# A two-layer graph kernel: its opening rewritten around zero matmuls, high parts cast by GpSimd, one mask moved, and its ending split

## The chip, the cores and the metric

The kernel runs on one core of a Trainium2 chip. A core has TensorE (PE in the rows) for matmuls, VectorE (DVE), ScalarE (ACT) and GpSimd (POOL) for elementwise work, and SyncE (SP), which here only issues DMAs. The metric is the device time of one execution in microseconds (us).

## The reference, cut to what matters

```python
# x: (8, 2048, 128); adj: (2048, 2048), zero where there is no edge
h = maximum(layernorm(x), 0)
x1 = einsum('bnf,nw->bwf', h, adj);  x2 = 2 * einsum('bnf,nw->bwf', x1, adj) - h   # used for both A1 and A2
x = x + relu(concat([h, x1, x2, x1, x2]) @ Theta1 + bias)                          # layer 0
h = maximum(layernorm(x), 0) @ w
e = leaky_relu(h @ a_src [:, :, None] + h @ a_dst [:, None, :], 0.2)
x = x + softmax(where(adj > 0, e, -inf)) @ h                                       # layer 1, per batch
```

## The kernel before, in words

**Layer 0** needs two products of the transposed adjacency with 2048 x 1024 matrices. Each is computed with Strassen's scheme on 1024 x 1024 blocks, seven block products in place of eight, so there are 14 products, numbered 0 to 13. A product runs in 16 chunks: a chunk is one 128 x 512 piece of the adjacency (or of a sum of its blocks) as four stationary tiles. Numbers are kept exact to more than one pass: the piece (`a_raw`) is split into a high part `a_hi` (a cast, function `high`, ScalarE) and a low part `a_lo` (a subtraction, `low`, VectorE), and the moving factor likewise (`parts`, by `high_part` and `low_part`). TensorE takes high x high, high x low and low x high, which makes 12 matmuls of 512 columns a chunk (lines 1281 to 1283).

**Slots.** Every engine's program is written as one loop over slots `s`; slot s is the one in which TensorE takes chunk s. Each engine takes its steps in program order and waits on semaphores. The high part of chunk s+3 is cast in slot s, once chunk s-1 has given its buffer free (a ring of four).

**Jobs.** During products 0 and 1 (slots 0 to 31) the slots also hold 32 jobs. Job j loads a row block of x (`load_x`), takes its statistics (`stats_a`: `bst`, `mv` on VectorE), `deviation` (`sd`, ScalarE), `norms` (`rstd`, `nmr`, VectorE), `normalise` (`h`, ScalarE), the transposes to `ht` (TensorE line 1202, copy by `copy_ht`), the split of `ht` (`high_h`, a cast on GpSimd to `h_hi`; `low_h` on VectorE), and `project_a`: eight matmul records with `t_cat` (line 1213), which start when `z0_staged` of the job before is set, then twelve with `h_hi` and `h_lo` (lines 1220 to 1222), which need `ht_lo_ready`. The results leave by `keep_z2`, `stage_z1` (ScalarE) and `stage_z0` (VectorE), and two of them are stored by `store_z` on GpSimd's queue.

**GpSimd** also makes the sums of adjacency blocks (`make_sum`, line 585), closes result tiles by adding a stored `z` (`close`, line 595: eight in slots 24 to 27 and 32 to 35, then from slot 106 to 129 one a slot, each after SyncE's `load_z`, which itself waits for the close two before), and makes the mask `adj > 0` in bf16 (`make_mask`, line 578). A mask piece is made in slot s for chunk s+5. SyncE then issues, in its turn for chunk c: the transpose of mask c-3 (line 443), the store of mask c-5 (line 451), the load of chunk c, and a `load_z`. So while masks are made, the load of chunk c stands behind mask c-3. In product 9, `residual(v)` on VectorE waits for the close of tile 32+v, and layer 1's first transposes wait for the statistics that follow it.

**Layer 1** runs eight batches of 256 matmuls with an fp32 weight matrix `wt`, built by VectorE in groups of four rows; at a batch's end `divide` (ScalarE, line 860) and `add` (VectorE, line 1048) write the result, and the last one is stored by SyncE in three pieces (line 556). `layer1_wide` is a second block for inputs whose scores span too far; here it is entered, makes an identity matrix on GpSimd, reads a flag and ends.

## Time and profile before

| | us |
|---|---|
| median of 3 runs | 1237.22 (1235.92 to 1238.5) |
| profiled execution, its own time | 1237.42 |
| its span | 1235.7 |
| TensorE busy in the span | 1211.0 (98%) |
| VectorE, ScalarE, GpSimd busy | 932.4, 465.6, 400.4 |

The span is the traced part of the execution; 1.72 us of its time lie around it. TensorE is busy nearly throughout, so the time changes only where TensorE waits, where its work takes longer, or at the two ends.

### The profile page before, as it was taken

The page shows a single profiled execution, that of the slowest core. Times are in us where ns is not written, and L with a number is a line of the kernel's source. Part 1 is how long each engine was busy: PE and PEld are TensorE (multiplying, and loading weights), DVE is VectorE, ACT ScalarE, POOL GpSimd, SP SyncE. Part 2 cuts the span into 40 slices and gives each one's busy share as a digit, 9 for nine tenths or more (in the row PEclk, how much of TensorE's full clock was granted, in tenths as well). Part 3 has the DMA queues.
Part 4 walks back from the last instruction along what each step waited for, and adds up shares of the span by engine and source line. Part 5 has one row for each costly group of instructions (what it writes and reads, how often), then busy time and mean ns, then how long its engine had stood idle before and what let it go on. Part 6 is the DMA issues. An engine that isn't in the chain of part 4 may idle for free. (4 is left out here: it accounts for less than half of the span.)

```text
span 1235.7 us, 21727 instructions
## 1 busy us (share of the span) xinstructions
PE 1211.0 (98%) x7944; PEld 1096.6 (89%) x7944; DVE 932.4 (75%) x1540; ACT 465.6 (38%) x1031; POOL 400.4 (32%) x411
## 2 busy tenths in 40 slices
PE   5999999999999999999999999999999999999997
PEld 4899888888888888888888889999999999999997
DVE  6767788977666667967698979977777777777773
ACT  6878763332332352662356774330101010111201
POOL 4652257655455596334134444110000000000000
PEclk9999999999999999999999999999999999999999
DMA  8995568989998789859768998413213140404011
GB/s 207 249 241 194 205 221 291 311 265 177 298 306 280 222 204 227 281 163 257 185 194 306 308 327 294 132 53 107 85 53 105 32 136 0 136 0 136 0 35 34
DMA packets 216772, 224.26 MB, mean 181 GB/s; under 512 B 79793, under 2 KB 148305, under 8 KB 215665
## 3 DMA queue, kind: packets, MB, share of 16 engines
q1 hardware_dynamic: 204416, 182.04, 52.3%
q0 software_dynamic: 12272, 41.18, 8.8%
q8 instruction: 44, 0.72, 0.2%
q14 instruction: 40, 0.32, 0.1%
HBM read 147.39 MB, written 67.39 MB: 174 GB/s over the span
## 5 line engine op out<-in xcount | busy, mean ns | idle before, releaser
L1300 PE MATMUL ps<-g,wt 128*128 128x129 f32 (+1 forms) x4096 | 463.8, 276 | 0.0
L1300 PEld LDWEIGHTS ps<-g,wt 128*128 128x128 f32 x4096 | 461.2, 192 | 1.5 <-issue 0.2
L1281 PE MATMUL ps<-parts,a_hi 128*128 128x512 f32 x896 | 354.2, 395 | 0.7 <-DVE w_ext L1140 0.4
L1283 PE MATMUL ps<-parts,a_lo 128*128 128x512 f32 x896 | 349.2, 390 | 0.0
L1282 PE MATMUL ps<-parts,a_hi 128*128 128x512 f32 x896 | 349.0, 390 | 0.0
L880 DVE TENSOR_TENSOR a_lo<-a_raw,a_hi 128x512 fp32r<-128x512 f32 x224 | 191.8, 857 | 124.5 <-ACT a_hi L695 123.6
L695 ACT ACTIVATE a_hi<-a_raw 128x512 fp32r<-128x512 f32 x224 | 141.0, 630 | 284.9 <-PE ps L1283 278.4
L1283 PEld LDWEIGHTS ps<-parts,a_lo 128*128 128x128 f32 x896 | 168.2, 188 | 35.9
L1281 PEld LDWEIGHTS ps<-parts,a_hi 128*128 128x128 f32 x896 | 168.4, 188 | 34.1 <-DVE blocks L938 0.9
L1282 PEld LDWEIGHTS ps<-parts,a_hi 128*128 128x128 f32 x896 | 168.5, 188 | 31.8
L1035 DVE SCALAR_TENSOR_TENSOR wt<-a_raw,rq,mt 128x2048 f32<-128x2048 f32 x64 | 149.3, 2349 | 44.2 <-PE ps L1300 44.2
L1035 DVE SCALAR_TENSOR_TENSOR wt<-s_b,rq,mt 128x2048 f32<-128x2048 f32 x64 | 149.3, 2346 | 29.8 <-PE ps L1300 29.7
L893 DVE TENSOR_TENSOR parts<-blocks,parts 128x512 fp32r<-128x512 f32 x112 | 96.7, 863 | 27.6 <-ACT parts L758 27.6
L595 POOL TENSOR_TENSOR blocks<-blocks,zin 128x512 f32<-128x512 f32 x64 | 90.9, 1421 | 75.4 <-DVE blocks L933 33.9
L716 ACT ACTIVATE h<-xt,nmr,rstd 128x128 f32<-128x128 f32 x256 | 105.3, 487 | 21.9 <-DVE nmr L962 21.6
L585 POOL TENSOR_TENSOR a_raw<-a_raw,xt 128x512 f32<-128x512 f32 x64 | 91.2, 1426 | 65.6 <-DMA xt<-sum_scratch 37.0
L860 ACT ACTIVATE scaled<-ps,rden 128x128 f32<-128x128 f32 x128 | 33.9, 415 | 183.0 <-DVE rden L1057 183.0
L643 POOL DMA_DIRECT2D out<-x_t x7 | 8.2, 1176 | 285.5 <-DVE x_t L1067 238.0
L578 POOL TENSOR_SCALAR mask<-a_raw 128x512 bf16<-128x512 f32 x48 | 77.8, 1623 | 30.7 <-DMA a_raw<-in_adj 30.2
L758 ACT ACTIVATE parts<-blocks 128x512 fp32r<-128x512 f32 x112 | 69.5, 621 | 0.3 <-DVE blocks L905 0.3
L785 ACT ACTIVATE rq<-g,dm 128x16 f32<-128x16 f32 x8 | 2.6, 323 | 171.5 <-DVE dm L1012 171.5
L944 DVE BATCH_NORM_STATS2 bst<-xt 128x6 f32<-128x128 f32 x256 | 55.6, 279 | 5.6 <-DMA xt<-in_x 4.5
(103 smaller groups left out, 1022.8 us busy)
## 6 DMA issues: line engine op xcount, KB each, us to landing
a_raw<-in_adj SPq DMA_DIRECT2D x160, 256.0 KB, 4.1
xt<-in_x SPq DMA_DIRECT2D x64, 256.0 KB, 4.0
z_scratch<-z_st POOLq DMA_DIRECT2D x64, 256.0 KB, 3.6
zin<-z_scratch SPq DMA_DIRECT2D x64, 256.0 KB, 3.7
sum_scratch<-a_raw SPq DMA_DIRECT2D x64, 256.0 KB, 4.1
a_raw<-sum_scratch SPq DMA_DIRECT2D x64, 256.0 KB, 4.3
xt<-in_adj SPq DMA_DIRECT2D x48, 256.0 KB, 4.6
g<-g_scratch SPq DMA_DIRECT2D x8, 1040.0 KB, 7.6
```

Of the source, the lines that this page charges most:

```text
L578: nc.gpsimd.tensor_scalar(mask[:, q, :], a, 0.0, None, ALU.is_gt).then_inc(mask_ready, 1)
L585: nc.gpsimd.tensor_tensor(a_raw[:, c % RAW_RING, :], a_raw[:, c % RAW_RING, :], second[:, q, :], ALU.add if n == 5 else ALU.subtract).then ...
L595: nc.gpsimd.tensor_tensor(tile, tile, zin[:, s, :], ALU.add).then_inc(closed, 1)
L695: nc.scalar.activation(a_hi[:, q].rearrange("p k c -> p (k c)"), a_raw[:, c % RAW_RING, :], ACT.Copy).then_inc(hi_ready, 1)
L716: done = nc.scalar.activation(h[:, j % 2, D * b:D * (b + 1)], xt[:, s, b, :], ACT.Relu, bias=nmr[:, s, b:b + 1], scale=rstd[:, s, b:b + 1])
L880: nc.vector.tensor_tensor(a_lo[:, q].rearrange("p k c -> p (k c)"), a_raw[:, c % RAW_RING, :], a_hi[:, q].rearrange("p k c -> p (k c)").bi ...
L893: nc.vector.tensor_tensor(parts[:, k, 1, :], factor_tile(n, k), parts[:, k, 0, :].bitcast(F32), ALU.subtract).then_inc(part_ready, 1)
L1035: nc.vector.scalar_tensor_tensor(wt[:, u, :], s_b[e], rq[:, e, 0, bass.ds(jj * NW + u, 1)], mt[:, jj * NW + u, :], ALU.max, ALU.mult).then ...
L1281: nc.tensor.matmul(acc(n, m), a_hi[:, q, mm, :], hi, start=k == 0, stop=False)
L1282: nc.tensor.matmul(acc(n, m), a_hi[:, q, mm, :], lo, start=False, stop=False)
L1283: last = nc.tensor.matmul(acc(n, m), a_lo[:, q, mm, :], hi, start=False, stop=k == TILES - 1)
L1300: last = nc.tensor.matmul(ps[:, t // PER, col:col + GC], wt[:, u, P * t:P * (t + 1)], g[e][:, jj * NW + u, 0:GC], start=opens, stop=True, ...
```

## The change

It has four parts. **The opening** (slots below 1) is written out by hand for each engine in place of the loop. TensorE begins with 14 matmuls on zeros (`WARM`), then takes jobs 0 to 2 and chunk 0 in an order of its own. The identity matrix is built by VectorE from ramps instead of by GpSimd, SyncE's first loads are reordered, the bias has a semaphore of its own, and the two small steps with layer 1's weights (`w_ext`), once in slots 29 to 31, stand in the opening. In the loop, `stage_z0` stands first in VectorE's slot, `copy_ht` and the `z` copies first in ScalarE's, and `load_x` first in SyncE's. **The high parts** of all 32 chunks of products 0 and 1 are cast by GpSimd (`pool_high`; the list is all of them). **The mask** of block (0, 0) is made in product 7 and no longer in product 0. **The ending**: the last two rows of the last group run bank by bank, an `add` follows one bank sooner, the result is stored in four pieces, and the wait for these stores moves into the second block, which has no identity matrix to make any more.

```diff
-MASKS = {0: 0, 4: 1, 8: 2, 10: 3}
-MASK_BLOCK = ((0, 0), (1, 1), (0, 1), (1, 0))
+MASKS = {4: 0, 7: 1, 8: 2, 10: 3}
+MASK_BLOCK = ((1, 1), (0, 0), (0, 1), (1, 0))
+CAST_BY_POOL = [c for c in range(2 * CHUNKS) if c < 3 or c >= 3]
+WARM = 14
+LAST_STORES = ((0, 2), (2, 4), (4, 5), (5, 6))
...
-            for j in range(4):
-                load_x(j)
-                if j == 2:
-                    sp.dma_start(th[:, :, :], theta.rearrange("(m f) o -> f m o", f=D)).then_inc(theta_in, DMA)
-                    sp.dma_start(bias_b[:, :], bias.partition_broadcast(P)).then_inc(theta_in, DMA)
-            for c in range(Q):
-                load_chunk(c)
+            load_x(0)
+            sp.dma_start(th[:, :, :], theta.rearrange("(m f) o -> f m o", f=D)).then_inc(theta_in, DMA)
+            load_x(1)
+            load_chunk(0)
...
         @block.gpsimd
         def _(pool):
-            nc.gpsimd.memset(ident[:, :], 0.0).then_inc(ident_ready, 1)
-            pool.wait_ge(ident_ready, 1)
-            nc.gpsimd.affine_select(out=ident[:, :], in_=ident[:, :], compare_op=ALU.not_equal, fill=1.0,
-                                    base=0, pattern=[[-1, P]], channel_multiplier=1).then_inc(ident_ready, 1)
...
+            def pool_high(c):
+
+                pool.wait_ge(a_in[c % RAW_RING], (c // RAW_RING + 1) * DMA)
+                if c >= Q:
+                    pool.wait_ge(chunk_used, c - Q + 1)
+                nc.gpsimd.tensor_copy(a_hi[:, c % Q].rearrange("p k c -> p (k c)"),
+                                      a_raw[:, c % RAW_RING, :]).then_inc(pool_hi, 1)
+
...
+            for s in range(1, LAST + NT):
                 for j in range(JOBS):
                     if project_slot(j) == s:
                         high_h(j)
                 for j in range(JOBS):
                     if project_slot(j) == s - 2:
                         store_z(j)
+                if s + 3 in CAST_BY_POOL:
+                    pool_high(s + 3)
                 if 0 <= s + 5 < LAST and (s + 5) // CHUNKS in MASKS:
                     make_mask(s + 5)
...
+            stats_a(0)
+            norms(0)
+            stats_a(1)
+            sum_thetas()
+            norms(1)
+            low_h(0)
+            stats_a(2)
+            low(0)
+            stage_z0(0)
...
+            pe.wait_ge(zeros_ready, 1)
+            for _ in range(WARM):
+                nc.tensor.matmul(ps[:, PS_W, 0:P], zeros[:, 0:P], zeros[:, 0:P], start=True, stop=True)
+            pe.wait_ge(ident_ready, 5)
+            transposes(0, PS_T)
+            project_a(0)
+            transposes(1, PS_T)
+            pe.wait_ge(w_in, 3 * DMA)
+            nc.tensor.transpose(ps[:, PS_W, 0:D], w_ext[:, 0:D], ident[:, :]).then_inc(w_done, 1)
+            project_a(1)
+            pe.wait_ge(set_up, 8)
+            nc.tensor.matmul(ps[:, PS_W, 0:2], w_t, a_cols, start=True, stop=True).then_inc(w_done, 1)
+            transposes(2, PS_T)
+            chunk(0)
+            project_a(2)
+            transposes(3, PS_T)
...
+            def bank_by_bank(b, e, slots):
+
+                for u in slots:
+                    pe.wait_ge(w_ready, b * NT + (NG - 1) * NW + (u + 1))
+                for t in range(NT):
+                    col = GC * (t % PER)
+                    for u in slots:
...
+                sp.wait_ge(part_stored, len(LAST_STORES) * DMA)
...
-            pe.wait_ge(ident_made, 2)
             where_wide(pe, batch)
```

```order
L561 MEMSET ident 128x128
L563 ISA [waits ident_ready]
L563 AFFINE_SELECT ident<-ident 128x128
L578 TENSOR_SCALAR mask<-a_raw 128x512 [waits a_in0]
L578 TENSOR_SCALAR mask<-a_raw 128x512 [waits a_in1]
L578 TENSOR_SCALAR mask<-a_raw 128x512 [waits a_in2]
L602 CAST h_hi<-ht 128x512 [waits ht_ready]
```

The same place after the change:

```order
L659 MEMSET scaled 128x512
L616 CAST h_hi<-ht 128x512 [waits ht_ready]
L608 CAST a_hi<-a_raw 128x512 [waits a_in0]
L608 CAST a_hi<-a_raw 128x512 [waits a_in1]
L616 CAST h_hi<-ht 128x512 [waits ht_ready]
```

The `ISA` row and the first three masks are gone from here, and the casts of `a_hi` have come in. GpSimd's program around slot 24, where the first `close` stands (`blocks<-blocks,zin`), before:

```order
L602 CAST h_hi<-ht 128x512 [waits projected,ht_ready]
L609 DMA z_scratch<-z_st 128x512 [waits z1_staged]
L611 DMA z_scratch<-z_st 128x512 [waits z0_staged]
L595 TENSOR_TENSOR blocks<-blocks,zin 128x512 [waits z_in0,added]
L602 CAST h_hi<-ht 128x512 [waits projected,ht_ready]
```

and after:

```order
L616 CAST h_hi<-ht 128x512 [waits projected,ht_ready]
L623 DMA z_scratch<-z_st 128x512 [waits z1_staged]
L625 DMA z_scratch<-z_st 128x512 [waits z0_staged]
L608 CAST a_hi<-a_raw 128x512 [waits chunk_used,a_in3]
L601 ISA
L601 TENSOR_TENSOR blocks<-blocks,zin 128x512 [waits z_in0,added]
L616 CAST h_hi<-ht 128x512 [waits projected,ht_ready]
```

The `ISA` row of the opening now stands ahead of the first `close`, between `high_h` of job 26 and `high_h` of job 27, and a cast of `a_hi` has come in ahead of it.

## Rows read from the trace of the kernel before

**Rows 1.** The page, part 1: busy us (share of the span) and instructions.

```profile
span 1235.7 us, 21727 instructions
PE 1211.0 (98%) x7944; PEld 1096.6 (89%) x7944; DVE 932.4 (75%) x1540; ACT 465.6 (38%) x1031; POOL 400.4 (32%) x411
```

**Rows 2.** Opening in order of time: start, length, instruction, [idle before <- who ended it].

```profile
4.03 0.87 DVE L944 BATCH_NORM_STATS2 bst<-xt 128x6 f32<-128x128 f32 x4 [2.90 <-DMA xt<-in_x]
6.78 1.65 ACT L716 ACTIVATE h<-xt,nmr,rstd 128x128 f32<-128x128 f32 x4 [1.14 <-DVE nmr L962]
9.97 0.28 POOL L563 TENSOR_SCALAR_AFFINE_SELECT ident<-ident 128x128 f32<-128x128 f32 x1 [8.90 <-issue]
10.31 1.11 PE L1202 MATMUL ps<-ident,h 128*128 128x128 f32 x4 [10.31 <-POOL ident L563]
14.18 1.12 PE L1202 MATMUL ps<-ident,h 128*128 128x128 f32 x4 [2.76 <-DVE t_lo L1131]
15.09 1.91 PE L1213 MATMUL ps<-t_cat,ht 128*128 128x128 f32 x8
...
24.52 0.40 PE L1281 MATMUL ps<-parts,a_hi 128*128 128x512 f32 x1
...
28.17 1.13 PE L1213 MATMUL ps<-t_cat,ht 128*128 128x128 f32 x8 [0.30 <-DVE z_st L972]
...
30.57 0.40 PE L1281 MATMUL ps<-parts,a_hi 128*128 128x512 f32 x1
```

**Rows 3.** Slot 24 in order of time, and GpSimd's other first library call.

```profile
155.91 0.61 POOL L602 CAST h_hi<-ht 128x512 fp32r<-128x512 f32 x1 [3.84 <-ACT ht L725]
156.99 0.54 POOL L611 DMA_DIRECT2D z_scratch<-z_st  x1
157.22 0.40 PE L1281 MATMUL ps<-parts,a_hi 128*128 128x512 f32 x1
163.23 0.40 PE L1281 MATMUL ps<-parts,a_hi 128*128 128x512 f32 x1
167.23 0.36 PE L1220 MATMUL ps<-t_hi,h_hi 128*128 128x256 f32 x1
...
783.28 0.71 POOL L638 PARTITION_ALL_REDUCE dm<-dm  x1 [11.07 <-issue]
```

**Rows 4.** TensorE's waits: who waited for whom, total us, times, longest.

```profile
PE ps L1213 <- DVE z_st L972: 1.5, 4, 0.8
PE ps L1281 <- DVE w_ext L1140: 0.4, 1, 0.4
```

**Rows 5.** Slots 106 to 141 in order of time.

```profile
400.25 2.99 POOL L595 TENSOR_TENSOR blocks<-blocks,zin 128x512 f32<-128x512 f32 x2
...
444.00 1.49 POOL L578 TENSOR_SCALAR mask<-a_raw 128x512 bf16<-128x512 f32 x1 [0.81 <-DMA a_raw<-in_adj]
...
463.23 1.68 POOL L578 TENSOR_SCALAR mask<-a_raw 128x512 bf16<-128x512 f32 x1 [0.26 <-DMA a_raw<-in_adj]
...
481.42 1.29 POOL L595 TENSOR_TENSOR blocks<-blocks,zin 128x512 f32<-128x512 f32 x1 [1.05 <-DVE blocks L927]
...
489.98 1.81 DVE L985 SCALAR_TENSOR_TENSOR xt<-blocks,xt 128x512 f32<-128x512 f32 x1
...
494.61 1.65 ACT L716 ACTIVATE h<-xt,nmr,rstd 128x128 f32<-128x128 f32 x4
...
497.57 0.60 PE L1202 MATMUL ps<-ident,h 128*128 128x128 f32 x4
```

**Rows 6.** The ending in order of time.

```profile
1219.83 8.20 PE L1300 MATMUL ps<-g,wt 128*128 128x129 f32 x72
1225.51 4.23 ACT L860 ACTIVATE scaled<-ps,rden 128x128 f32<-128x128 f32 x16 [52.03 <-DVE rden L1057]
1233.44 0.20 POOL L1448 MEMSET ident_wide<- 128x128 f32 x1 [56.16 <-POOLq L179]
1233.79 0.29 POOL L1450 TENSOR_SCALAR_AFFINE_SELECT ident_wide<-ident_wide 128x128 f32<-128x128 f32 x1 [0.15 <-POOL ident_wide L1448]
```

More of the change, by code:

```diff
@@ L643, in store @@
                 pool.dma_start(out_v[b], x1[e]).then_inc(stored[e], DMA)
-            for s in range(-5, LAST + NT):
+            nc.gpsimd.memset(zeros, 0.0).then_inc(zeros_ready, 1)
+            high_h(0)
+            pool_high(0)
+            pool_high(1)
+            high_h(1)
+            pool_high(2)
+            high_h(2)
+            store_z(0)
+            pool_high(3)
+            for s in range(1, LAST + NT):
                 for j in range(JOBS):
@@ L799, in _ @@
             nc.scalar.activation(eps_root[:, :], eps_t[:, :], ACT.Sqrt)
[L801 to L807 removed]
+            deviation(0)
+            normalise(0)
+            deviation(1)
+            copy_ht(0, PS_T)
+            normalise(1)
+            deviation(2)
+            keep_z2(0)
+            copy_ht(1, PS_T)
+            high_part(0, 0)
+            stage_z1(0)
+            normalise(2)
+            deviation(3)
+            copy_ht(2, PS_T)
+            keep_z2(1)
+            stage_z1(1)
+            high_part(0, 1)
+            normalise(3)
+            deviation(4)
+            normalise(4)
+            deviation(5)
+            for s in range(1, LAST + NT):
                 for j in range(JOBS):
@@ L814, in _ @@
                         stage_z1(j)
+                if s < LAST - 3 and s + 3 not in CAST_BY_POOL:
+                    high(s + 3)
+                for n in (0, 7):
+                    for m in range(TILES):
+                        if done_slot(n, m) == s:
+                            copy_product(n, m)
                 for k in range(TILES):
@@ L968, in stage_z0 @@
                 dve.wait_ge(projected, j + 1)
+                if j == 0:
+                    dve.wait_ge(bias_in, DMA)
                 if j >= 2:
@@ L1105, in _ @@
                         low_h(j)
-                for j in range(JOBS):
-                    if project_slot(j) == s - 1:
-                        stage_z0(j)
+                if s < LAST - 3:
+                    low(s + 3)
                 for n in range(PRODUCTS):
```

198 lines of the change are left out of this document (112 added, 86 removed).

## The prediction

> **What bounds the kernel now.** I read the page's first part, then TensorE's list of waits, then the rows in order of time at the places that the change touches. The page shows TensorE busy 1211.0 of 1235.7 us [rows 1]: 24.7 us are all that it waits. So edits that only unload another engine are worth what they take from those waits, and an edit that makes TensorE wait anew costs in full, because its later work cannot be sped up to catch it up.
>
 The data were ready sooner: the first normalised block was made from 6.78 to 8.43. Then 2.76 us pass until the summed thetas are there. And TensorE works at the lower of its two clocks (1.2 GHz) at first: the eight records of `project_a` take 1.91 us at 15.09 and 1.13 us at 28.17, the four transposes 1.11 us at 10.31 and 0.60 us at 497.57 [rows 2, 5]. Chunk 0 starts at 24.52 and chunk 1 at 30.57.
>
> **The opening, worked out.** The work from the first transposes to chunk 1 is the same in both kernels: four sets of transposes, three projections, one chunk. At the higher clock (2.4 GHz) that is 4 x 0.45 to 0.60, 3 x 2.4 (28.17 to 30.57, one projection) and 2.7 (what is left of the 6.05 us from 24.52 to 30.57 after a projection, a set of transposes and the 0.30 us wait): some 12 us. The start: x lands by 4.03 as before, four statistics and aggregates take 1.2 us, the standard deviation 0.3 and `norms` 0.3, and they no longer stand behind job 1's; so `h` runs from about 6.0 to 7.7 and the first transposes follow at about 8.0, when the zeros' matmuls end (14 of 128 columns at the lower clock; the 1.91 us hold four such, two records each, so 0.48 us each, 6.7 us from 1.3 on). VectorE's identity is some 15 tiny instructions, 2 to 3 us, hidden before x lands at 4.03; were they twice as long, they would push everything by up to 2 us. Without any wait chunk 1 would start at 8 + 12 = 20, 10.6 us sooner. But the written order has waits: `ht` copy, cast and subtraction take 0.6, 0.6 and 0.7 us before each projection's second part, `norms(1)` stands behind the six theta instructions (some 2 us), `stage_z1(0)` behind two other copies, `deviation(3)` behind a wait for the `w` steps. Following these step by step puts chunk 0 at about 17, chunk 1 at 22.8, and costs another 1.6 us ahead of chunk 2, because VectorE takes three sets of statistics in a row there. I take **-6.3 us**. The ends are -10.6 (no waits) and -2.5 (only the earlier first transpose counts).
>
> **The code load, moved.** GpSimd's first library instruction is now the first `close`, and its `ISA` row stands behind `pool_high(27)` and ahead of `high_h(27)`. In slot 24 of the old trace, GpSimd ends its two stores at 157.53, 0.3 us after chunk 24 starts [rows 3]. Add the cast of `a_hi` (0.6 us, the length of the `h_hi` cast), the load and the close (1.3): with 8.90 us the load ends 9.8 us after chunk 24's start, the close at 11.1, `high_h(27)` at 11.7, `low_h(27)` at 12.5. TensorE wants the last one 4.0 us after chunk 25's start (163.23 to 167.23), and chunk 25 starts 5.5 us after chunk 24, so at 9.5. It waits **+3.0 us**; with the 11.07 us that the other first library call took at 783.28 [rows 3], +5.2. Two slots on, the late store of `z` is just in time. What stands behind the load on GpSimd is `high_h(27)`, `store_z(25)` and `pool_high(28)`; only the first has no slot to spare. The Trainium skill, GPSIMD Engine Reference, section Instruction dispatch, puts the load ahead of a first call at about 6 us. By that figure TensorE would wait 0.1 us here, and the sum would be 2.9 us lower. Rows 2 and 3 hold 8.90 and 11.07 us for whole idle stretches, and the sum goes by the first.
>
> **High parts by GpSimd; small waits.** 32 casts of 0.6 us leave ScalarE and enter GpSimd, in slots of 5.5 us in which GpSimd then holds a cast, a cast and two DMA issues (2.3 us): hidden, and each has three slots until TensorE needs it. Were that cover gone, a slot would lose 0.6 us, 19 us in all; nothing in the rows points to it. TensorE waited four times for `stage_z0`, 1.5 us, and 0.4 us for the weights' step [rows 4]; both are moved out of the way. The last slots of the old stretch were also longer than 5.5 us. I take **-1.8 us**, between 0 and -2.5.
>
> **The mask in product 7.** In product 0 it cost TensorE nothing, so removing it there gains nothing. In product 7 it meets the closes, one a slot from 106 to 129. Masks are made ahead by five, so slots 107 to 129 hold a mask and a close each: product 7's and, as before, product 8's first seven. Where both already stand together, six pairs take 444.00 to 463.23, 3.2 us each [rows 5], while TensorE's slot is 2.72 us. From 401.7 (slot 107, the second close of the first row) the old GpSimd reached slot 130 at 463.23, after 61.5 us. With 23 pairs of 2.79 us (1.49 and 1.30, nobody in the way) it would take 64.2, with 3.2 us 73.7; since VectorE has only one subtraction a slot in much of product 7, I take 3.1: 71.3, so it arrives 9.8 us late. It does not recover: the load of chunk c waits behind mask c-3, and the seven masks from 463.23 to 481.42 took 2.6 us each, TensorE's own pace. What is late next is close 32 (ended 482.7), which `residual(0)` read at 489.98: 7.3 us of cover; the `h` after it ended at 496.26 and its transposes came at 497.57: 1.3 more [rows 5]. So TensorE waits 9.8 - 8.6 = **+1.2 us**. The ends: 0 at 2.9 us a pair and less, +3.6 at 3.2, +7 at 3.35. SyncE gets a transpose and a store more a slot, in the same places as in the stretch that gave the 3.2 us.
>
> **The ending.** TensorE ended at 1228.03 and ScalarE's 16 copies at 1229.74 (0.26 us each) [rows 6]. Bank by bank, four of six banks are copied while TensorE works, and only four tiles are left: ScalarE ends at about 1228.9, 0.8 us sooner. The identity matrix behind the stores' landing (1233.44 to 1234.08) is gone, 0.6 us. **-1.4 us**, between -0.5 and -3, since the flag's reading may now hide behind the landing too.
>
> **The sum.** -6.3 + 3.0 - 1.8 + 1.2 - 1.4 = -5.3 us. The profiled execution took 1237.42, so 1232.1; it lies 0.2 us above the median shown, so the change against that is -5.1 us, 0.4%.
>
> **The rivals.** (a) *Slower: GpSimd's pairs of mask and close take 3.5 us each.* For it speaks that they wait for one another's data (the close for `load_z`, which SyncE issues behind two mask DMAs) and that single pairs in the old stretch came near it; against, the mean of six. Then GpSimd is 19 us late, TensorE waits 10.4, and the time is 1232.1 - 1.2 + 10.4 = 1241.3. It decides from 3.44 us a pair on. (b) *TensorE drops back to 1.2 GHz in the opening's waits.* For: it has five waits of 0.3 to 1 us there; against: it kept the higher clock across waits of 0.30 and 0.80 us before. The two projections and transposes would take twice as long, +4: 1236.1. (c) *The opening is bound by its loads.* The old fourth x landed by 10.65 only [rows 2], and chunk loads now go ahead of it; if job 3 holds TensorE, the gain of the opening is 3 us: 1235.4. (d) *The code load and the mask are both hidden*, the load by being short or because VectorE has time to catch up, the masks at 2.9 us a pair: 1232.1 - 3.0 - 1.2 = 1227.9. (e) *The high parts by GpSimd don't help at all*, since ScalarE was not waited for: the third term is then nearer to 0.5, 1233.4, within the forecast.
>
> **How the numbers follow.** Forecast as summed, each term within its ends: 0.57; (a) 0.08; (b) 0.09; (c) 0.09; (d) 0.17. 0.2% is 2.5 us, about what a measurement of this kernel can tell from no change. Faster by more needs less than 1234.7: the forecast nearly whole (0.55), (d), and a little of (b) and (c): 0.75. Slower by more needs over 1239.7: (a) and a little else, 0.08. The rest, 0.17, is the same. The range reaches to (d) and over (b): 1227.2 to 1236.8.
>
> **What the changed profile would show.** TensorE busy with zeros from about 1.3, the first transposes near 8, chunk 0 near 17, chunk 1 near 23. One GpSimd idle stretch "issue" of some 9 us ahead of the first close and, on TensorE, a wait of 3 us ahead of the `h_hi` matmuls of slot 25. GpSimd's pairs in product 7 at about 3.1 us, close 32 about 10 us later in relation to chunk 136, and a wait of 1 to 2 us ahead of layer 1's first transposes. No GpSimd instruction at the end. It would be wrong if the opening's waits are longer than followed here, or if masks and closes hinder each other more than in the six pairs.

## The result and the profile after

The changed kernel is slower: 1248.41 us, median of 6 runs (1243.94 to 1250.97), against 1237.73 us (1235.92 to 1239.51) for the kernel before. The ratio is 1.0087, with a 95% interval of 1.0076 to 1.0098. The forecast was 1232.1, so it was off by 16 us, and in sign. The profiled execution took 1250.31 us, its span 1248.6, 12.9 more than before.

The page of the changed kernel, part 1, as in [rows 1]:

```profile
span 1248.6 us, 21796 instructions
PE 1219.5 (98%) x7972; PEld 1102.4 (88%) x7972; DVE 934.5 (75%) x1553; ACT 451.3 (36%) x999; POOL 420.6 (34%) x440
```

TensorE is idle for 29.1 us in place of 24.7, and busy for 8.5 us more. Of that, 4.88 us are the 28 small records on zeros that came in, in a time when TensorE had nothing else to do (below, at 1.43). The other 3.6 us come from the same matmuls as before, so on balance these ran slower. What TensorE waits for now, as in [rows 4] (who waited for whom, total us, times, longest):

```profile
PE ps L1288 <- ACT h L742: 9.1, 2, 7.9
PE ps L1371 <- ACT blocks L727: 3.5, 2, 1.8
PE ps L1299 <- DVE z_st L1037: 3.2, 2, 2.6
PE ps L1311 <- DVE h_lo L935: 2.6, 5, 0.6
PE ps L1371 <- DVE blocks L975: 1.5, 1, 1.5
PE ps L1399 <- POOL scaled L659: 1.4, 1, 1.4
PE ps L1371 <- DVE a_lo L928: 0.7, 2, 0.5
```

The large ones are layer 1's first transposes (7.9 us for the normalised block), accumulator banks that ScalarE and VectorE hold (3.5 and 1.5), and one late `z_st` (2.6). In order of time on TensorE, as in [rows 2], [rows 3], [rows 5] and [rows 6]:

```profile
1.43 4.88 PE L1399 MATMUL ps<-scaled 128*128 128x128 f32 x28 [1.43 <-POOL scaled L659]
7.54 0.63 PE L1288 MATMUL ps<-ident,h 128*128 128x128 f32 x4 [1.22 <-ACT h L742]
8.86 1.16 PE L1299 MATMUL ps<-t_cat,ht 128*128 128x128 f32 x8 [0.69 <-ACT ht L751]
...
17.36 0.47 PE L1371 MATMUL ps<-parts,a_hi 128*128 128x512 f32 x1
...
65.19 0.47 PE L1371 MATMUL ps<-parts,a_hi 128*128 128x512 f32 x1 [1.76 <-ACT blocks L727]
...
157.02 0.47 PE L1371 MATMUL ps<-parts,a_hi 128*128 128x512 f32 x1 [1.47 <-DVE blocks L975]
...
167.39 0.39 PE L1311 MATMUL ps<-t_hi,h_hi 128*128 128x256 f32 x1 [0.55 <-DVE h_lo L935]
...
174.92 1.74 PE L1299 MATMUL ps<-t_cat,ht 128*128 128x128 f32 x8 [2.65 <-DVE z_st L1037]
...
510.65 1.11 PE L1288 MATMUL ps<-ident,h 128*128 128x128 f32 x4 [7.90 <-ACT h L742]
511.42 0.78 PE L1371 MATMUL ps<-parts,a_hi 128*128 128x512 f32 x1
...
1236.72 7.31 PE L1460 MATMUL ps<-g,wt 128*128 128x129 f32 x64
```

I laid the starts of the chunks in both traces beside each other. The table is this difference at the places where it changes (start after minus start before, us).

| chunk | before | after | difference | forecast of the step since the last row | measured |
|---|---|---|---|---|---|
| 4 | 47.09 | 41.24 | -5.85 | -6.3 | -5.85 |
| 24 | 157.22 | 157.02 | -0.20 | 0 | +5.65 |
| 33 | 201.08 | 204.50 | +3.42 | +3.0 - 1.8 | +3.62 |
| 128 | 459.48 | 462.90 | +3.42 | 0 | 0 |
| 144 | 504.72 | 520.63 | +15.91 | +1.2 | +12.49 |
| end of span | 1235.7 | 1248.6 | +12.9 | -1.4 | -3.0 |

So the opening did what was forecast, and three later stretches took it back more than three times over. Single executions differ in such a table too: the profile of before_ending, whose opening is that of the kernel before, is 1.3 us later from chunk 1 on.

**Product 8 (chunks 128 to 143).** Close 32, `residual(0)` and layer 1's first transposes stand in slots 136, 138 and 141, so still in product 8, and not in product 9 as said above of the residual. In order of time: the first mask of product 7's pairs, the 24th, close 32, and what VectorE, GpSimd and ScalarE do behind it:

```profile
405.20 1.92 POOL L584 TENSOR_SCALAR mask<-a_raw 128x512 bf16<-128x512 f32 x1
...
481.29 3.90 POOL L584 TENSOR_SCALAR mask<-a_raw 128x512 bf16<-128x512 f32 x2
...
498.79 1.60 POOL L601 TENSOR_TENSOR blocks<-blocks,zin 128x512 f32<-128x512 f32 x1
502.43 1.78 DVE L1050 SCALAR_TENSOR_TENSOR xt<-blocks,xt 128x512 f32<-128x512 f32 x1 [3.18 <-DMA xt<-in_x]
...
505.52 3.37 POOL L601 TENSOR_TENSOR blocks<-blocks,zin 128x512 f32<-128x512 f32 x2
506.02 1.75 DVE L941 TENSOR_TENSOR parts<-blocks,parts 128x512 fp32r<-128x512 f32 x1
507.89 1.02 DVE L1025 SCALAR_TENSOR_TENSOR nmr<-mv,rstd 128x4 f32<-128x4 f32 x1
508.95 1.65 ACT L742 ACTIVATE h<-xt,nmr,rstd 128x128 f32<-128x128 f32 x4 [2.05 <-DVE nmr L1025]
```

The 23 pairs of mask and close took 76.1 us (405.20 to 481.29), 3.31 us each. Close 32 ended at 500.39, `residual(0)` waited 2.0 us more for its x, and the transposes came 8.2 us after that (7.6 before, 1.3 of it slack). In that chain stand two steps of VectorE that run while GpSimd, late, still makes closes: `parts` took 1.75 us and the tiny `nmr` 1.02. The same two took 0.68 and 0.17 in the trace of before, where no close ran beside them (the second and third row here; the first is the first mask of its pairs, which matters further down):

```profile
439.89 1.93 POOL L578 TENSOR_SCALAR mask<-a_raw 128x512 bf16<-128x512 f32 x1
...
493.61 0.68 DVE L893 TENSOR_TENSOR parts<-blocks,parts 128x512 fp32r<-128x512 f32 x1
494.41 0.17 DVE L962 SCALAR_TENSOR_TENSOR nmr<-mv,rstd 128x4 f32<-128x4 f32 x1
```

That is 1.9 us, all that the chain is longer by. The Trainium skill, SBUF — State Buffer, section SBUF: two separate sides, says that VectorE's two-input operations and GpSimd share a pair of ports which the first to start holds for its whole instruction; the rows agree, with 1.1 and 0.85 us more beside two closes of 3.37. The clock that the throttle granted, by windows (length, busy time of PE, PEld, DVE, ACT, POOL, then the share of full speed, DMA share, GB/s):

```profile
508.00:510.00 2.00, 0.00 (x0) 0.00 (x0) 2.00 (x3) 1.05 (x3) 1.46 (x2) 0.50 0.91 232
510.00:512.00 2.00, 1.35 (x6) 1.26 (x7) 1.93 (x11) 1.64 (x4) 0.54 (x1) 0.50 0.97 202
...
516.00:518.00 2.00, 2.00 (x13) 1.76 (x12) 1.02 (x7) 0.89 (x2) 0.14 (x1) 0.85 1.06 346
```

During the wait the clock fell to 0.50, the lower of its two levels (1.2 GHz), and stayed there until about 517. The 12 matmuls of chunk 142 come 0.43 us apart instead of 0.23: chunk 142 alone lost 2.4 us (the difference goes from 13.50 to 15.90), the transposes 0.5. So the 12.5 us are 7.9 of this wait, 2.9 of slow work behind it, and some 1.6 that was lost bit by bit between chunks 132 and 140 (0.24 and 0.47 of it are waits for `a_lo`).

**Slot 24.** GpSimd there, as in [rows 3]:

```profile
164.78 1.27 POOL L601 TENSOR_TENSOR blocks<-blocks,zin 128x512 f32<-128x512 f32 x1 [8.61 <-issue]
```

The code load came where it was expected, with 8.61 us. TensorE waited only 0.55 at `h_lo` in slot 25 but 2.65 in slot 26, for `stage_z0` (above, at 174.92), and behind that second wait it was at the lower clock again (the eight records took 1.74 us where 1.06 is usual). VectorE ahead of that `stage_z0`:

```profile
168.53 1.77 DVE L928 TENSOR_TENSOR a_lo<-a_raw,a_hi 128x512 fp32r<-128x512 f32 x1 [1.19 <-POOL a_hi L608]
171.24 1.76 DVE L953 TENSOR_TENSOR blocks<-blocks 128x512 f32<-128x512 f32 x1
174.11 0.66 DVE L1037 TENSOR_TENSOR z_st<-ps,bias_b 128x512 f32<-128x512 f32 x1
```

The subtraction `low(28)` waited 1.19 us for `pool_high(28)`, a cast that GpSimd made late, behind the load. From 168.53 on VectorE was not idle until `stage_z0` began, and three two-input steps on the way took 1.77, 1.09 and 1.76 us, where 0.68 is usual.

**Banks (chunks 8, 16, 24).** ScalarE ahead of chunk 8:

```profile
63.47 0.60 ACT L758 ACTIVATE blocks<-ps 128x512 f32<-128x512 f32 x1 [1.72 <-PE ps L1313]
64.44 2.08 ACT L727 ACTIVATE blocks<-ps 128x512 f32<-128x512 f32 x4
```

Chunk 8 begins a new row of result tiles and needs the banks of the last one. Their copies (`copy_product`, line 727) now stand behind `keep_z2` (line 758) and `stage_z1`, which wait for the projection's last matmul (L1313). So the copies start only after the projection is over, and TensorE waits 1.76 us for the first. At chunk 24 VectorE's `add_product` (L975) stands behind `stage_z0` in the same way.

### The profile page after: what moved, and what is told of

Same layout as the page of the kernel before. It is cut to its first block, busy times and chain, and to the rows that moved or that the text cites. A ratio compares the mean times of both kernels' runs of the same rounds, so it can differ in the third digit from the quotient of the medians.

```text
span 1248.6 us, 21796 instructions
## 1 busy us (share of the span) xinstructions
PE 1219.5 (98%) x7972; PEld 1102.4 (88%) x7972; DVE 934.5 (75%) x1553; ACT 451.3 (36%) x999; POOL 420.6 (34%) x440
## 4 chain that ended last, share of the span: by engine, by line
PE 82%; DMA 6%; POOL 4%; DVE 3%; issue 2%; SPq 2%; ACT 1%; DVEq 0%; POOLq 0%; ACTq 0%
PE ps L1390 36%; PE ps L1371 12%; PE ps L1373 12%; PE ps L1372 12%; PE ps L1324 2%; DMA a_raw<-in_adj 2%; PE ps L1288 2%; PE ps L1299 2%; DMA xt<-sum_scratch 2%; POOL mask L584 2%; POOL blocks L601 1%; PE ps L1311 1%; PE ps L1312 1%; PE ps L1313 1%; DMA sum_scratch<-a_raw 1%
## 5 line engine op out<-in xcount | busy, mean ns | idle before, releaser
L1390 PE MATMUL ps<-g,wt 128*128 128x129 f32 (+1 forms) x4032 | 456.7, 276 | 0.0
L1390 PEld LDWEIGHTS ps<-g,wt 128*128 128x128 f32 x4032 | 454.0, 192 | 1.5 <-issue 0.2
L721 ACT ACTIVATE a_hi<-a_raw 128x512 fp32r<-128x512 f32 x192 | 121.1, 631 | 288.7 <-PE ps L1373 248.1
L941 DVE TENSOR_TENSOR parts<-blocks,parts 128x512 fp32r<-128x512 f32 x112 | 99.9, 892 | 19.9 <-ACT parts L784 19.8
```

What stands on the lines that cost most here:

```text
L721: nc.scalar.activation(a_hi[:, q].rearrange("p k c -> p (k c)"), a_raw[:, c % RAW_RING, :], ACT.Copy).then_inc(hi_ready, 1)
L941: nc.vector.tensor_tensor(parts[:, k, 1, :], factor_tile(n, k), parts[:, k, 0, :].bitcast(F32), ALU.subtract).then_inc(part_ready, 1)
L1390: last = nc.tensor.matmul(ps[:, t // PER, col:col + GC], wt[:, u, P * t:P * (t + 1)], g[e][:, jj * NW + u, 0:GC], start=opens, stop=True, ...
```

## The experiments

Unless said otherwise an edit is made to the changed kernel, and the ratio is to the kernel before. "Loss to chunk 144" is the growth of the difference to the kernel before between chunks 128 and 144 (12.5 in the changed kernel), and "the wait" TensorE's wait ahead of layer 1's first transposes (7.90 there).

**mask_in_0.** The mask goes back to product 0, with its first five pieces in GpSimd's opening.

```diff
-MASKS = {4: 0, 7: 1, 8: 2, 10: 3}
-MASK_BLOCK = ((1, 1), (0, 0), (0, 1), (1, 0))
+MASKS = {0: 0, 4: 1, 8: 2, 10: 3}
+MASK_BLOCK = ((0, 0), (1, 1), (0, 1), (1, 0))
...
             pool_high(1)
+            make_mask(0)
             high_h(1)
```

> The changed kernel with the mask of block (0, 0) back in product 0 (the first five pieces written into GpSimd's opening). Theory: the 12.5 us that TensorE loses between chunks 128 and 144 come from the masks that share slots 107 to 122 with the closes; without them the loss is what it was, so 1248.4 - 12.5 = 1236, give or take 1.5, the closes take 2.4 us each again and no transposes wait. Rival 1: the loss came from the late code load or the casts on GpSimd, which shifted something that meets in product 8: then the time stays above 1244. Rival 2: the masks now hold up GpSimd's casts in product 0: then a new loss of 2 us or more appears between chunks 0 and 16.

1242.52 us (1241.77 to 1242.83), ratio 1.0038 [1.0024, 1.0052]. The loss to chunk 144 is gone (0.0), and so is the wait. But the opening gave its gain back: chunk 1 starts at 31.89. GpSimd in this kernel's opening shows why:

```profile
19.15 1.53 POOL L584 TENSOR_SCALAR mask<-a_raw 128x512 bf16<-128x512 f32 x1 [7.63 <-issue]
20.66 0.60 POOL L616 CAST h_hi<-ht 128x512 fp32r<-128x512 f32 x1
```

A mask is an instruction that needs its code loaded, and I had put the first one ahead of `high_h(1)`: TensorE waited 7.3 us for `h_lo`. So the new opening's gain depends on where such a load stands in it. That part of the run is my edit's fault, not the mask's.

**before_mask_7.** The kernel before with only the two lines of masks changed.

> The kernel before with only the mask moved from product 0 to product 7. Theory: the mask costs 12 us by itself, whatever the opening and the high parts do: 1237.5 + 12 = 1249.5. Rival: alone it costs as little as 1 to 4 us (1238.5 to 1241.5), and the rest needs the other parts of the change.

1244.47 us (1243.25 to 1247.04), ratio 1.0062 [1.004, 1.0083]. The difference is -2.5 us from the opening to chunk 128 (no masks ahead of `h_hi` there), and then 8.9 is lost to chunk 144, with a wait of 7.2 us and the lower clock behind it. So this edit alone makes the kernel slower, and the loss needs nothing of the new opening, though it is 8.9 here and not the 12 that I expected. The -2.5 us is one execution's; it is more than the 1.3 us by which the opening of before_ending differs with no edit to it.

**masks_1_4_7_10.** Product 7 keeps its masks, and product 8's go to product 1.

```diff
-MASKS = {4: 0, 7: 1, 8: 2, 10: 3}
-MASK_BLOCK = ((1, 1), (0, 0), (0, 1), (1, 0))
+MASKS = {1: 0, 4: 1, 7: 2, 10: 3}
+MASK_BLOCK = ((0, 1), (1, 1), (0, 0), (1, 0))
```

> The changed kernel with block (0, 1)'s mask in product 1 in place of product 8, so that product 7's masks still meet the closes in slots 107 to 122, but none are made in slots 123 to 138. Theory: GpSimd falls some 9 us behind by slot 122, catches up a little in the closes alone, and no chunk load or x load stands behind a mask when product 9 is opened: the loss of 9 to 12 us between chunks 128 and 144 goes whole or nearly, at most 1 us is left. Product 1's masks trigger the code load in slot 11 in place of 24, and cost 3 to 6 us there as it did in slot 24. In all about 1238. Rival: sharing with the closes by itself is what costs: then 4 us or more remain between chunks 128 and 144, and the time is over 1242.

1235.66 us (1235.37 to 1239.0, 10 runs), ratio 0.9986 [0.9976, 0.9995]. No wait, and a loss of 0.0. GpSimd behind product 7:

```profile
472.05 1.47 POOL L601 TENSOR_TENSOR blocks<-blocks,zin 128x512 f32<-128x512 f32 x1 [0.87 <-DMA zin<-z_scratch]
482.67 2.54 POOL L601 TENSOR_TENSOR blocks<-blocks,zin 128x512 f32<-128x512 f32 x2 [9.15 <-DVE blocks L975]
```

Without product 8's masks GpSimd makes up what it is late, and is 9.15 us early at close 32. So masks in product 7 are not what costs; masks in 7 with masks in 8 right behind them are. Not all of the gain on the changed kernel is the masks': the code load moved too, to slot 11 (7.07 us). From chunk 24 to 33 the difference now falls by 1.5 us, where it grew by 3.6, and from chunk 8 to 16 it grows by 4.6, where it grew by 2.0.

**load_x_first, half_mask_7, sync_order, sync_order_half_mask.** Four runs on why the pairs are slow and the chain behind them long. The first issues `load_x` for the residual ahead of all else in SyncE's turn:

```diff
+                for v in range(JOBS):
+                    if x_slot(v) == c - 7:
+                        load_x(JOBS + v)
...
-                for v in range(JOBS):
-                    if x_slot(v) == c - 7:
-                        load_x(JOBS + v)
```

> The changed kernel with layer 1's loads of x ahead of the mask transpose, the mask store and the chunk load in SyncE's turn. In the changed kernel VectorE's first residual waited last for x (3.18 us, to 502.43), 2 us after close 32 had ended at 500.39. Theory: both are late because they stand behind masks, so the load that comes some 2 us sooner moves the first residual by at most 2 us, and of the loss of 12.5 us between chunks 128 and 144 some 10 stay: 1246. Rival: x is what holds TensorE, the closes are not: then the loss falls by 5 us or more, to 1243 or less.

1246.09 us (1245.71 to 1246.76), ratio 1.0065 [1.0049, 1.0082]; loss 7.3, wait 4.35. `residual(0)` now started right behind close 32, 0.03 us after it:

```profile
500.66 0.69 DVE L1050 SCALAR_TENSOR_TENSOR xt<-blocks,xt 128x512 f32<-128x512 f32 x1 [1.18 <-POOL blocks L601]
```

And the transposes came 6.5 us behind it and not 8.2: in this profile the step on x took 0.69 us for 1.78, and `nmr` 0.36 for 1.02. The second makes only 32 of 512 columns of product 7's masks:

```diff
-                nc.gpsimd.tensor_scalar(mask[:, q, :], a, 0.0, None, ALU.is_gt).then_inc(mask_ready, 1)
+                if n == 7:
+                    nc.gpsimd.tensor_scalar(mask[:, q, 0:32], a[:, 0:32], 0.0, None, ALU.is_gt).then_inc(mask_ready, 1)
+                    return
+                nc.gpsimd.tensor_scalar(mask[:, q, :], a, 0.0, None, ALU.is_gt).then_inc(mask_ready, 1)
```

> The changed kernel in which GpSimd makes only 32 of the 512 columns of each mask piece of product 7 (that part of the mask is left out, so the output of layer 1 is not the reference's); SyncE's transposes, stores and loads are all there. Theory: GpSimd's own time for mask and close makes it late, so the loss between chunks 128 and 144 (9 to 12.5 us) falls to under 1 and the time to 1238 or less. Rival: SyncE's queue and the mask DMAs make the closes late; then 6 us or more of it stay.

1243.17 us (1242.47 to 1245.5), ratio 1.0044 [1.003, 1.0058]; loss 5.7, wait 3.85. GpSimd in product 7 of this kernel:

```profile
443.32 0.29 POOL L585 TENSOR_SCALAR mask<-a_raw 128x32 bf16<-128x32 f32 x1 [0.81 <-DMA a_raw<-in_adj]
444.09 1.28 POOL L604 TENSOR_TENSOR blocks<-blocks,zin 128x512 f32<-128x512 f32 x1 [0.48 <-DMA zin<-z_scratch]
446.28 0.39 POOL L585 TENSOR_SCALAR mask<-a_raw 128x32 bf16<-128x32 f32 x1 [0.91 <-DMA a_raw<-in_adj]
```

A pair is 1.6 us of work here and still takes 3.0 us (443.32 to 446.28). GpSimd now waits for both loads. So the pace of these pairs is only in part GpSimd's time; my expectation of a loss under 1 us fell. One candidate for the rest is the ring of loads: chunk c's load stands behind mask c-3's transpose in SyncE's turn. The third run turns that order round, the loads ahead of the masks' transpose and store:

```diff
-                if 0 <= c - 3 < LAST and (c - 3) // CHUNKS in MASKS:
-                    turn_mask(c - 3)
-                if 0 <= c - 5 < LAST and (c - 5) // CHUNKS in MASKS:
-                    store_mask(c - 5)
...
+                if 0 <= c - 3 < LAST and (c - 3) // CHUNKS in MASKS:
+                    turn_mask(c - 3)
+                if 0 <= c - 5 < LAST and (c - 5) // CHUNKS in MASKS:
+                    store_mask(c - 5)
```

> The changed kernel with SyncE's turn in another order: chunk load, z load and x load first, then the mask's transpose and store. Theory 1 (SyncE's order costs most): the load of chunk c no longer stands behind mask c-3, so GpSimd can catch up in the masks of product 8, and x no longer waits behind them: the loss between chunks 128 and 144 falls from 9 to 12.5 us to under 3, and the time to 1240. Theory 2 (GpSimd's time for mask and close costs most): the pairs stay at 3.3 us, close 32 stays over 10 us late, and 6 us or more of the loss stay.

1247.06 us (1244.06 to 1247.59), ratio 1.0074 [1.0057, 1.009]. The profiled execution was the fastest of the four; in it the pairs took 3.23 us, the loss was 5.8 and the wait 4.2. The median is only 1.3 us under that of the changed kernel and the intervals of the ratios overlap, so the profile shows the best that this order does. The fourth has both edits:

> The same with 32 of 512 columns of product 7's masks made (that part of the mask is left out). If SyncE's order and GpSimd's time are the whole cause, nothing is lost between chunks 128 and 144, and the pairs of mask and close take 2.7 us or less in place of 3.02. If 3 us or more are lost, it is the DMA traffic of the masks itself.

One run, 1243.02 us; pairs of 3.05 us, loss 4.2, wait 2.52. Its clock around the transposes behind that wait:

```profile
504.00:506.00 2.00, 1.40 (x6) 1.30 (x7) 1.93 (x11) 1.59 (x4) 0.54 (x1) 0.57 1.02 274
```

Neither edit removes the loss, nor do both. This table takes the four runs apart along the chain (from the rows of GpSimd, VectorE and TensorE of each profile; a delay is against TensorE, that is less the difference at chunk 128):

| kernel | pair (product 7's sixteen, product 8's seven) | close 32 late by | close 32 to residual | residual to transposes | the wait |
|---|---|---|---|---|---|
| changed | 3.31 (3.25, 3.44) | 14.3 | 2.0 | 8.2 | 7.90 |
| load_x_first | 3.24 (3.24, 3.27) | 12.8 | 0.0 | 6.5 | 4.35 |
| half_mask_7 | 3.11 (3.02, 3.33) | 8.4 | 2.3 | 8.3 | 3.85 |
| sync_order | 3.23 (3.19, 3.32) | 8.9 | 2.0 | 8.3 | 4.20 |
| both | 3.05 (2.93, 3.32) | 7.3 | 1.7 | 8.5 | 2.52 |

Each row is one execution, and these differ: in copy_first, one_zero_matmul, load_code_early and scalar_highs, whose masks, closes and loads stand as in the changed kernel, close 32 was 10.8, 11.4, 13.6 and 14.2 us late and the wait was 6.4, 7.1, 8.5 and 8.5 us. So sync_order's 8.9 is 2 to 5 us better, and load_x_first's 12.8 no better.

The cover, with everything behind it on time, is 8.6 us. With both edits close 32 is inside it; what TensorE waits for then is the x, late in every kernel but load_x_first, and the long way from the residual on, with GpSimd's closes beside it. The pairs' pace and the residual's own path are two causes that add up: half_mask_7 makes the first smaller, and load_x_first takes x out of the second. Both edits leave product 8's masks whole. Against TensorE's 2.72 us a slot, its seven whole pairs at 3.32 give 4.2 us of delay, and the sixteen cut ones at 2.93 give 3.4: more of what is left comes from pairs that the edit did not touch. Why even the cut ones take 2.93 is open; the traffic of the masks' DMAs is a candidate that no run here takes away in product 7.

**copy_first.** ScalarE's copies of the banks go ahead of the `z` copies again.

```diff
+                for n in (0, 7):
+                    for m in range(TILES):
+                        if done_slot(n, m) == s:
+                            copy_product(n, m)
                 for j in range(JOBS):
                     if project_slot(j) == s - 1:
                         keep_z2(j)
                         stage_z1(j)
```

> The changed kernel with ScalarE's copies of product 0's finished tiles put ahead of the copies of the projection's results in the slot. Theory: TensorE's waits of 1.76 us at chunks 8 and 16 come only from that order (the copies that free the accumulator banks stand behind a step that waits for the projection TensorE has just to make), so both waits go and chunk 24 starts 3.5 to 4.5 us sooner; the time falls by as much, to 1244.5. Rival: the banks are late in any order, since the high parts' move to GpSimd or VectorE's order holds ScalarE up: then the waits stay or turn into waits for the ht copy, and the time stays within 1 us.

1243.64 us (1243.02 to 1244.24), ratio 1.0051 [1.0034, 1.0069]. The waits at chunks 8 and 16 are gone: the difference is -5.51 at chunk 4 and -5.51 at chunk 16, where it had gone from -5.85 to -1.92. The loss to chunk 144 stays (9.0).

**load_code_early.** A tiny two-input addition on GpSimd right behind the memset of the zeros, so that the code is loaded while nothing needs GpSimd.

```diff
+            pool.wait_ge(zeros_ready, 1)
+            nc.gpsimd.tensor_tensor(scaled[:, 8, 0:2], scaled[:, 0, 0:2], scaled[:, 0, 2:4], ALU.add)
```

> The changed kernel with one tiny two-input add on GpSimd behind the zeros, so that the code load stands in the opening and not in slot 24. Theory: the load holds GpSimd some 9 us from 1.5 us on, so high_h(0) comes at about 11 in place of 9 us, the opening gets 1 to 2 us longer, and the loss of 4 to 5 us between chunks 24 and 30 shrinks by about 3: net -1 to -2 us. Rival: the loss in slots 25 to 28 comes from VectorE's additions of product 1 and not from the load: then it stays, and the time rises by the 1 to 2 us of the opening.

1245.06 us (1243.92 to 1245.68), ratio 1.0059 [1.0041, 1.0077]. From chunk 24 to 33 the difference now goes from 2.03 to 0.35: -1.7 in place of +3.6, so the load in slot 24 cost 5.3 us. The opening is 2.2 us worse than after's (-3.63 at chunk 3), and in this profile the clock fell within it, which takes part of that:

```profile
12.00:14.00 2.00, 2.00 (x12) 2.00 (x12) 1.27 (x7) 0.43 (x2) 0.01 (x1) 0.51 0.55 165
```

**scalar_highs.** The high parts of all but the first chunks on ScalarE again (`CAST_BY_POOL = [0, 1, 2, 3]`).

> The changed kernel with the high parts of chunks 4 to 31 cast by ScalarE again, nothing else. Theory: the casts on GpSimd gain nothing before slot 24, where nobody waited for ScalarE's, and cost in slots 24 to 28, where they stand around the code load and the sums: 1 to 2 us sooner without them, 1247. Rival: ScalarE, relieved of them, gave the 1.7 us that the small waits lost: then the time rises by 1 to 2 us, and chunks 8 and 16 wait longer.

1251.78 us (1250.72 to 1252.68), ratio 1.011 [1.0093, 1.0127]. The median is 3.4 us above that of the changed kernel, though the intervals of the ratios just overlap. I expected 1247; the rival, longer waits at chunks 8 and 16, is what came. TensorE at chunk 8 of this kernel:

```profile
65.67 0.77 PE L1371 MATMUL ps<-parts,a_hi 128*128 128x512 f32 x1 [2.27 <-ACT blocks L727]
66.24 0.63 PE L1372 MATMUL ps<-parts,a_hi 128*128 128x512 f32 x1
```

The casts stand in ScalarE's slot where the bank copies are late, so the wait grew from 1.76 to 2.27, and here the clock fell with it (0.63 against 0.40). In these profiles taking the casts off ScalarE helps as long as it holds banks late; see the combined kernels for what it does once it does not.

**one_zero_matmul.** `WARM = 1` in place of 14.

> The changed kernel with 1 matmul on zeros in place of 14. Theory: TensorE's first projections and transposes then run at 1.2 GHz as they did before (1.9 us in place of 1.16 for the eight records), so chunk 1 starts 2 to 4 us later than at 22.9 and the time rises by as much, to 1251. Rival: the opening is bound by the other engines' chain, and TensorE's clock is hidden: chunk 1 within 1 us of 22.9.

1248.61 us (1246.83 to 1250.65), ratio 1.0078 [1.0061, 1.0095]. Its first matmuls:

```profile
7.81 1.08 PE L1288 MATMUL ps<-ident,h 128*128 128x128 f32 x4 [5.58 <-ACT h L742]
9.58 2.07 PE L1299 MATMUL ps<-t_cat,ht 128*128 128x128 f32 x8 [0.69 <-ACT ht L751]
```

Without the zeros the transposes take 1.08 us and the eight records 2.07, against 0.63 and 1.16, and chunk 1 starts 2.0 us later (24.90). The whole time did not follow (0.2 us); the later waits differ by more than that between executions. The zeros do not make it sure either: with all 14 of them chunk 1 starts at 22.88 to 23.46 in seven of the eight profiles with the change's opening, but at 24.89 in the eighth, load_x_first, where the granted clock fell to 0.50 at 12 to 14 us.

**before_ending.** The kernel before with the new ending alone.

> The kernel before with only the new ending (last two rows bank by bank, earlier adds, four stores, no identity matrix in the second block). Theory: 3 us sooner, as the two profiles show from TensorE's end to the span's end less what moved ahead of it: 1235. Rival: 1.4 us, as predicted: 1236.6.

1235.15 us (1234.32 to 1235.75, 10 runs), ratio 0.9978 [0.9968, 0.9987]. The last matmul ends 4.5 us ahead of the span's end (1229.47 and 1234.0) in place of 7.7: -3.1 us, the same as in the changed kernel.

**The combined kernels.** Four kernels put the mends together. First masks in products 1, 4, 7, 10, with the bank copies and additions first in their slots and the code loaded early:

> The changed kernel with all that the first runs suggest: ScalarE's copies and VectorE's additions of finished tiles ahead of the projection's results, the code load in the opening, and the masks in products 1, 4, 7 and 10. Theory: from 1248.4 the masks' loss (9 to 12), the two waits for ScalarE's copies (3.6), the one for VectorE's additions at chunk 24 (1.5) and the net of the early load (3.1) come off: 1230 to 1232, 0.5% faster than before. Rival: without those losses another wait takes their place and the time stays above 1235.

1231.29 us (1229.76 to 1233.86), ratio 0.9943 [0.9926, 0.996]. The bank waits are gone: from chunk 4 to 16 the difference stays at -2.57. Then the same with the high parts of chunks 4 to 31 on ScalarE:

> The combined kernel (masks in 1, 4, 7, 10) with the high parts of chunks 4 to 31 cast by ScalarE as before; GpSimd keeps the first four. Theory: in slots 27 and 28 GpSimd's casts, sums and closes run back to back, and VectorE's two-input operations stretch while they do (a low part took 3.00 us there); without the casts the loss of 2.3 us between chunks 27 and 29 shrinks, and the time falls by 1 to 2 us, to 1229.5. Rival: ScalarE's slot, in which the cast now stands behind the projection's copies, gets late, and the time rises by 1 us or more.

1230.32 us (1229.7 to 1230.79), ratio 0.9934 [0.9918, 0.9951]. From chunk 24 to 33 this profile gains 0.1 us, and the one with the casts on GpSimd, the slowest of its four executions, loses 2.0. Then two kernels with SyncE's loads first as well, one with the masks where the change has them (4, 7, 8, 10), one with 1, 4, 7, 10:

> The change's masks (4, 7, 8, 10), with all mends: SyncE's order, ScalarE's copies and VectorE's additions first, code load in the opening, ScalarE's high parts. If the mends hold together, within 2 us of the kernel with masks in 1, 4, 7, 10 (1230.3), so 1230 to 1232; if product 8 still loses 3 us, 1233.

> The best kernel so far (masks in 1, 4, 7, 10, scalar high parts, code load early) with SyncE's new order. It lost nothing between chunks 32 and 224, so no gain there; 1230 within 1 us, or up to 1 us less if loads that come sooner shorten slots 24 to 28.

With 4, 7, 8, 10: 1238.22 us (1233.14 to 1239.66, 10 runs), ratio 0.9998 [0.9985, 1.001]. TensorE came to chunk 128 10.0 us sooner than in the changed kernel, GpSimd's close 32 ended 10.7 us sooner (489.68), and the wait is 7.9 us again, the loss 11.4. Whatever is mended ahead of it, the loss stays (two of its ten executions, 1233.1 and 1234.8, may have been spared part of it, which no profile shows). With 1, 4, 7, 10: **1229.0 us (1228.63 to 1229.25), ratio 0.9925 [0.9909, 0.9942]**, the fastest of all and 19 us under the changed kernel. TensorE's longest waits in it are in the opening and slot 27:

```profile
PE ps L1313 <- DVE h_lo L937: 3.4, 3, 1.4
PE ps L1401 <- POOL scaled L659: 1.4, 1, 1.4
```

## Why the prediction was wrong

- **What bounds the kernel: right.** The losses found are waits of TensorE, or slow work right behind one.
- **The opening, -6.3: right.** It measured -5.85 at chunk 4; chunk 0 started at 17.36 and chunk 1 at 22.88, for 17 and 22.8. The first transposes came at 7.54 for 8.0, the zeros took 4.88 us for 6.7. The zeros are worth 2.0 us of it in the profile of one_zero_matmul, and 1.4 to 2.0 against the seven profiles named there. That the old masks in product 0 cost nothing, as the prediction has it, is in doubt: before_mask_7 without them is 2.5 us sooner from the opening on.
- **The code load, +3.0: the length right, the price not.** The load took 8.61 us for 8.90. (The Trainium skill, GPSIMD Engine Reference, section Instruction dispatch, puts it at about 6 us; the 18 traces of this case have 7.07 to 9.67.) But it cost 5.3 us (load_code_early). The wait that was forecast, at `h_lo`, was 0.55 and not 3.0, and that was for the most part luck: the bank wait of 1.47 us held chunk 24 back, so the load began 0.9 us before chunk 24's start, where the forecast had 0.9 behind it. The step that failed is "only the first has no slot to spare". `pool_high(28)` had its slots until TensorE needs the cast, but VectorE's `low(28)` needs it at once, and `stage_z0` is queued behind `low(28)`: TensorE waited 2.65 us for it, and the clock fell behind that wait. The late store of `z` was in time for it: VectorE was not idle ahead of `stage_z0`, so it did not wait for a store. That the load is the cause, load_code_early shows; the links between are read from the rows.
- **High parts and small waits, -1.8: right in size in one run, and not settled.** With the load away the stretch gains 1.7 in load_code_early, but it loses 2.0 in combined_1_4_7_10, which also has GpSimd's casts and the early load. The rival that the high parts don't help was right in its reason once the bank waits are gone: then ScalarE does them as well or better (1230.32 against 1231.29, intervals that overlap).
- **The new order inside ScalarE's and VectorE's slots: left out, +5.65.** The change names it (`z` copies first), and the sum had no term for it. It is a step that moves an instruction ahead of others on the same engine: `keep_z2` and `stage_z1` wait for the projection, and the bank copies are queued behind them. copy_first gives back the two waits at chunks 8 and 16 and what stands behind them, 3.9 us between chunks 4 and 16; the other 1.7, at chunk 24, is gone in the combined kernels, where `add_product` stands first again.
- **The mask in product 7, +1.2: the failed term, +12.5.** The mechanism was right: GpSimd comes late out of product 7, does not recover under product 8's masks, and layer 1's first transposes wait. The sizes were not. (1) The pairs took 3.31 us, not 3.1: GpSimd was 14.6 us late against TensorE, not 9.8. The six pairs of [rows 5] were a sample of 19 us for a stretch of 76, and lowering their 3.2 to 3.1 went the wrong way. The old stretch held seven pairs, not six. The one left out is the first and longest, 4.11 us from its mask at 439.89 to the next at 444.00. With it the mean is 3.33, and the prediction's own way of counting gives a wait of 6.6 us. (2) The cover of 8.6 us was counted along one path, and the residual had a second one: its x, in SyncE's turn behind the masks' DMAs, came 2.0 us after close 32, and the steps from there to the transposes took 8.2 us for 6.3, since GpSimd's late closes now lay beside VectorE's steps. By the prediction's own formula 14.3 (close 32's delay) - 8.6 gives 5.7, and with 2.0 and 1.9 it is 9.6: the 7.9 of the wait and the 1.6 lost just ahead of it, within 0.1. (3) The lower clock behind the wait, 2.9 us, which the prediction had as rival (b), for the opening only; there it came in one of the eight profiles with the change's opening (load_x_first), in four of the five with the code load in it, and behind the wait of 7.3 us in mask_in_0. Rival (a) had the right place and sign and, with 10.4, nearly the size, but at 0.08 and by a pace of 3.5 us a pair, which was not reached.
- **The ending, -1.4: right in sign, too small.** It gave -3.0 to -3.1, the far end of its range. The reading of the flag did go under the landing of the stores.

What stays open is why pairs take 2.93 us even with the masks cut down and SyncE's loads first, and what the loads' new order is worth: close 32 was 8.9 us late in sync_order and 13.5 in sync_order_mended, and 10.8 to 14.3 with the old order.

## What to carry to other kernels

An engine that must keep a pace over 30 slots should be costed by the mean over a whole such stretch, its slowest part included, and its work placed where a stretch without that work follows: here the same masks cost nothing in product 7 once product 8 was free, and 9 to 12 us when it was not. When code is put in another order, list for each moved wait what is queued behind it on its engine, banks of the accumulator first. A step has slack only if everything that stands behind its reader on the reader's engine has it too. And a wait of a busy TensorE is priced with the slow work that may follow it.

## What the runs showed of the hardware

The clock after a wait varied from one execution to the next. After TensorE's wait of about 2.65 us in slot 26, the profile of the changed kernel shows the lower level:

```profile
174.00:176.00 2.00, 1.08 (x6) 1.11 (x7) 1.97 (x8) 0.92 (x3) 0.12 (x1) 0.81 0.93 328
176.00:178.00 2.00, 2.00 (x12) 2.00 (x11) 0.78 (x2) 1.92 (x5) 0.01 (x1) 0.50 0.61 219
```

In load_x_first, half_mask_7 and sync_order the same wait of 2.64 to 2.66 us was followed by matmuls at full pace; in copy_first, one_zero_matmul and sync_order_half_mask it was not. All eleven waits ahead of layer 1's first transposes, from 2.52 to 8.50 us, were followed by 5 to 12 slow matmuls of the next chunk, 1.0 to 2.4 us. The waits of 1.76 us at chunks 8 and 16 were followed by full pace in every profile but one. The Trainium skill, TensorE: Matmul & The Clock Gate, Part 1, says that an idle TensorE falls to the lower clock and that the point of the change moves from run to run; the same wait with two outcomes agrees. It also fits the wider spread of the kernels with such waits (7 us over six runs of the changed kernel, 0.6 us over four of the fastest one), though no run here isolates it, and copy_first and load_x_first, which have such waits too, spread by 1.2 and 1.1 us over four runs each.

The granted clock does not show everything: in one_zero_matmul it reads 1.00 from 6 to 10 us, and the records there take twice as long all the same. In the kernel before it reads 1.00 from 14 to 18 us too, where the eight records take 1.91 us; that TensorE ran at 1.2 GHz there is read from their length alone.

GpSimd's first code load took 7.07 to 9.67 us over the 18 traces. It stood ahead of the first mask, addition or `affine_select`; casts and memsets ran ahead of it.
